# A gated cross-attention and feed-forward block: key products shared between VectorE and ScalarE, and output-weight splits moved

## What was changed

A third of the key products of groups 1 to 3 (every third of each group's 32, ten a group) is copied out by ScalarE. Two pairs of output-weight splits of FIRST stand one head earlier in the programs of ScalarE and VectorE. In a second row with more than two units (steps 10 and 11), the splits stand behind the softmax on ScalarE, and behind softmax and accumulation on VectorE.

```diff
-    return turn[0] in ("K", "L1", "L2") or (turn[0] == "M" and turn[1] == 0)
+    return turn[0] in ("K", "L1", "L2") or (turn[0] == "M" and (turn[1] == 0 or turn in KEYS_BY_ACT))
...
-    return turn[0] in ("C", "M", "L1", "A")
+    return turn[0] in ("C", "M", "L1", "A") and turn not in KEYS_BY_ACT
...
+KEYS_BY_ACT = {turn for sg in range(1, SG) for turn in key_turns(sg)[2::3]}
...
+            def key_product_out(turn):
+                _, sg, h, c2 = turn
+                ps = on(turn)[:, :].rearrange("p (c b m) -> p c b m", c=2, b=BATCH)
+                wait_made(act, turn)
+                act.wait_ge(m_ready, (sg - 1) * MP)
+                nc.scalar.activation(m_raw[:, h, 2 * c2:2 * c2 + 2, :], ps[:, :, 0, :], ACT.Copy)
+                nc.scalar.activation(m_stage[free_stage(act, turn)][:, :, :, :].rearrange("p b c m -> p c b m"),
+                                     ps[:, :, 1:BATCH, :], ACT.Copy).then_inc(act_turn, 1)
...
             def products_out(turns):
                 for turn in turns:
+                    if turn in KEYS_BY_ACT:
+                        key_product_out(turn)
...
-                    if t >= SH - 2 and turn[3] == MC // 2 - 1:
-                        for unit in wo_units(FIRST)[2 * t - 8:2 * t - 6]:
+                    if SH - 3 <= t < SH - 1 and turn[3] == MC // 2 - 1:
+                        for unit in wo_units(FIRST)[2 * t - 6:2 * t - 4]:
                             split_wo_hi(unit)
...
-                for unit in wo_units(WOVEN.get((n, 1), ())):
+                units = wo_units(WOVEN.get((n, 1), ()))
+                long_row = len(units) > WO_RING // 2
+                for unit in units if not long_row else ():
                     split_wo_hi(unit)
...
                 if ahead:
                     split_m_hi(i + 1, 3)
+                for unit in units if long_row else ():
+                    split_wo_hi(unit)
...
-                    elif turn[0] == "M":
+                    elif turn[0] == "M" and turn not in KEYS_BY_ACT:
                         key_product_out(turn)
...
-                    if turn[2] >= SH - 2 and turn[3] == MC // 2 - 1:
-                        for unit in wo_units(FIRST)[2 * turn[2] - 8:2 * turn[2] - 6]:
+                    if SH - 3 <= turn[2] < SH - 1 and turn[3] == MC // 2 - 1:
+                        for unit in wo_units(FIRST)[2 * turn[2] - 6:2 * turn[2] - 4]:
                             split_wo_lo(unit)
...
-                for unit in wo_units(WOVEN.get((n, 1), ())):
+                units = wo_units(WOVEN.get((n, 1), ()))
+                long_row = len(units) > WO_RING // 2
+                for unit in units if not long_row else ():
                     split_wo_lo(unit)
...
                     accumulate(n - 2, 0)
                     accumulate(n - 2, 1)
+                for unit in units if long_row else ():
+                    split_wo_lo(unit)
```

## The computation

```python
x = x + tanh(g_xattn) * xattn(layernorm(x), ctx)     # x: 4 items x 512 tokens x 1024, ctx: 4 x 64 x 1024
x = x + tanh(g_ffn) * ffn(layernorm(x))
# xattn: 32 query heads on 8 groups of keys and values, 128 wide
q = (query @ Wq + bq); k, v = split(kv @ Wkv + bkv)
attn = softmax(q k^T / sqrt(128)); o = attn v; return o @ Wo + bo
# ffn
x1, x2 = split(x @ w12.T + b12); return (silu(x1) * x2) @ w3.T + b3
```

## Where the time went without the edit

| What | Value |
|---|---|
| time, median of 3 (lowest to highest) | 1514.17 us (1512.73 to 1515.05) |
| the profiled execution: its time, its span | 1514.56 us, 1512.7 us |
| TensorE matmuls, busy | 1479.1 us (98%) |
| VectorE, ScalarE, GpSimd, busy | 1078.6 us (71%), 665.8 us (44%), 323.5 us (21%) |
| granted TensorE clock, mean | 0.997 |
| key products out, on VectorE: 128x128 copy, 128x384 copy | 0.29 us, 0.55 us |
| output weights, 128x512: high part on ScalarE, low part on VectorE | 0.62 us, 0.68 us |

### One profiled run, no edit

How to read it: one execution, slowest core, us unless ns; L and a number is a source line. 1 busy time by engine, 2 the same in 40 slices (tenths; PEclk the granted TensorE clock), 3 DMA queues, 4 the chain that set the end, 5 groups by cost and what they waited for, 6 DMA issues and landing times. The chain is left out here.

```text
span 1512.7 us, 19337 instructions
## 1 busy us (share of the span) xinstructions
PE 1479.1 (98%) x6944; PEld 1231.2 (81%) x6944; DVE 1078.6 (71%) x1675; ACT 665.8 (44%) x1026; POOL 323.5 (21%) x380
## 2 busy tenths in 40 slices
PE   9989999999899999999999999999999999999999
PEld 9977878777688888888888888887887888878887
DVE  5547667667578777887778877777776876677664
ACT  5676445445634343343433434335543643363221
POOL 1423323232212322023220232200032024200000
PEclk9999999999899999999999999999999999999999
DMA  9778767666453545246562465515255645475443
GB/s 364 258 262 283 230 203 235 207 230 229 174 179 107 168 162 179 76 99 170 160 179 71 104 166 148 139 56 195 84 188 188 219 126 193 144 289 173 166 166 111
DMA packets 170220, 267.74 MB, mean 177 GB/s; under 512 B 24976, under 2 KB 93712, under 8 KB 167824
## 3 DMA queue, kind: packets, MB, share of 16 engines
q1 hardware_dynamic: 124272, 170.03, 36.9%
q0 software_dynamic: 24064, 79.71, 14.5%
q10 hardware_dynamic: 21792, 16.78, 3.4%
HBM read 169.97 MB, written 96.50 MB: 176 GB/s over the span
## 5 line engine op out<-in xcount | busy, mean ns | idle before, releaser
L992 PE MATMUL ps_o<-v_hi,pt_hi 128*128 128x512 f32 x512 | 205.6, 401 | 2.5 <-DVE m_stage L1584 2.5
L992 PE MATMUL ps_s<-m_hi,x_hi 128*128 128x512 f32 x512 | 201.0, 392 | 0.0
L994 PE MATMUL ps_o<-v_hi,pt_lo 128*128 128x512 f32 x512 | 200.1, 391 | 0.0
L994 PE MATMUL ps_s<-m_hi,x_lo 128*128 128x512 f32 x512 | 199.5, 390 | 0.0
L993 PE MATMUL ps_o<-v_lo,pt_hi 128*128 128x512 f32 x512 | 199.5, 390 | 0.0
L993 PE MATMUL ps_s<-m_lo,x_hi 128*128 128x512 f32 x512 | 199.2, 389 | 0.0
L1303 ACT ACTIVATE pt_hi<-ps_t 128x512 fp32r<-128x512 f32 x64 | 38.1, 595 | 252.9 <-PE ps_t L1093 252.9
L1712 DVE TENSOR_TENSOR l_lo<-l_raw,l_hi 128x512 fp32r<-128x512 f32 x168 | 125.1, 789 | 1.1 <-ACT l_hi L1312 1.1
L1648 DVE TENSOR_TENSOR probs<-ps_s,sbias 128x512 f32<-128x512 f32 x64 | 44.1, 689 | 109.8 <-PE ps_s L994 64.7
L992 PE MATMUL ps_o<-r_hi,l_hi 128*128 128x512 f32 x288 | 112.8, 392 | 5.3 <-DVE c_sb L1831 2.0
L1681 DVE SCALAR_TENSOR_TENSOR acc<-ps_o,tanh_g,acc 128x512 f32<-128x512 f32 x128 | 93.0, 745 | 34.5 <-PE ps_o L994 34.4
(11 more groups left out here) (205 smaller groups left out, 3139.1 us busy)
## 6 DMA issues: line engine op xcount, KB each, us to landing
v_scratch<-v_stage POOLq DMA_DIRECT2D x96, 256.0 KB, 4.1
m_scratch<-m_stage POOLq DMA_DIRECT2D x96, 192.0 KB, 5.1
r_raw<-r_scratch SPq DMA_DIRECT2D x18, 1024.0 KB, 8.5
wo_raw<-wo SPq DMA_DIRECT2D x64, 256.0 KB, 3.2
m_raw<-m_scratch SPq DMA_DIRECT2D x64, 256.0 KB
v_raw<-v_scratch SPq DMA_DIRECT2D x16, 1024.0 KB
l_raw<-w SPq DMA_DIRECT2D x64, 256.0 KB, 3.8
wq_ring<-wq_t SPq DMA_DIRECT2D x48, 256.0 KB, 5.4
```

Of the source, the lines that this page charges most:

```text
L992: pe.matmul(ps, w_hi_ap, m_hi_ap, start=first, stop=False, skip_group_check=resumed)
L994: return pe.matmul(ps, w_lo_ap, m_hi_ap, start=False, stop=final, skip_group_check=resumed)
```

## Timing with the edit

The kernel needs nearly the same time, 0.38% less.

| | Before | After |
|---|---|---|
| time, median (lowest to highest, 6 runs each) | 1513.93 us (1512.29 to 1518.16) | 1508.63 us (1507.86 to 1509.75) |
| the profiled execution: its time, its span | 1514.56 us, 1512.7 us | 1507.86 us, 1506.1 us |
| matmuls, busy | 1479.1 us | 1478.5 us |
| VectorE, ScalarE, busy | 1078.6 us, 665.8 us | 1057.9 us, 684.2 us |

The ratio is 0.9962 (95% interval 0.9950 to 0.9974): faster, by 5.3 us of the medians. The matmuls took nearly as long as before; what changed is above all how long TensorE stood between them. The two profiled executions are 6.7 us apart, more than the medians, as the one after is the fastest of its six.

What follows compares the result with a forecast made beforehand. TensorE, busy 98% of the span and running its program in order, was taken to bound the kernel. The terms -3.2 - 2.4 + 1.5 - 1.5 + 0.5 summed to -5.1 us; predicted 1509.2 us, range 1505.5 to 1513.0.

Steps and rivals of the forecast that it cites:

- The first step of the reasoning: Whole kernel: only TensorE's idle time while later items' products are woven into the attention can change, some 15 us in all.
- Splits of the first part: FIRST, output weights of units 4 to 7 split one head earlier: two 1.80 us TensorE waits shrink, -3.2 us.
- the loads were in before: FIRST: the weight loads for units 4 to 7 had already landed, so 3.2 us of 3.6 us could be won.
- the 0.4 us kept back: FIRST: of the 3.6 us in two TensorE waits, only 3.2 us were taken as won.
- Step 11: Last long second row: splits behind the softmax replace a 6.94 us TensorE wait by about 5 us elsewhere, -2.4 us.
- Step 10: Row before the last long one: splits now follow two accumulations, the second needing the last attention product, +1.5 us.
- Key products (keys times query weights) off VectorE: Groups 1 to 3: bank waits of 2.5 us for staging copies shrink, -1.5 us; ScalarE's splits queue behind key products, +0.5 us.
- The strongest way to the other side: Low clock over the whole last row, ScalarE's key-product waits delaying splits and evictions every step: 1516 us; slower given 0.07.

## Review

### Why the prediction was right

The predicted time was 1509.2 us, by five terms that summed to -5.1 us (from the median of 1514.17 us before that gives 1509.07 us, not 1509.2); 1508.63 us were measured, 5.3 us less than before. The main cause of the gain is where the splits of the output weights stand in the programs of ScalarE and VectorE, and not how busy VectorE is. In the first part (FIRST), TensorE waited 1.80 us ahead of each of two pairs of value products, and now waits 0.48 us once; in the last long second row, that of step 11, a wait of 6.94 us for a bank became one of 4.40 us for weights. With the earlier splits of the first part alone the kernel took 1510.58 us against 1513.40 us, a ratio of 0.9981 (0.9972 to 0.9990); in the whole change that part is worth 3.06 us by TensorE's timeline, and the last long row 3.51 us. The share of the last row rests on the traces: with the long rows changed alone, the loss in step 10 hid most of it (1512.61 us, ratio 0.9993, 0.9984 to 1.0001).

That the sum came so close is in part luck. By the traces the first part gave 0.1 us less than forecast, the key products 0.4 us less and step 10 cost 0.3 us more, while step 11 gave 1.1 us more. The first step of the reasoning, that only some 15 us of TensorE's idle time while products are woven into the attention can be won, was also too narrow: before, TensorE idled 18.0 us in steps 0 to 11, and the 3.6 us of the first part lie ahead of them.

- **Splits of the first part, -3.2 us forecast.** Measured 3.06 us in the whole change and 2.49 us alone. The two waits of 1.80 us went. The step that failed in it is that "the loads were in before": the second load of a pair was not, ScalarE waited 1.42 us for it (1.97 us in the kernel with these splits alone), and TensorE stood 0.48 us (1.03 us) for a bank that ScalarE emptied late, which the forecast had only as the 0.4 us kept back. In ScalarE's timeline after:

```profile
85.28 0.62 ACT L1270 ACTIVATE wo_hi<-wo_raw 128x512 fp32r<-128x512 f32 x1
87.33 0.63 ACT L1270 ACTIVATE wo_hi<-wo_raw 128x512 fp32r<-128x512 f32 x1 [1.42 <-DMA wo_raw<-wo]
```

- **Step 11, -2.4 us forecast.** The mechanism was right: ScalarE no longer waits for a load ahead of the softmax, the accumulations begin 8.4 us after the step's transposition instead of 14.2 us (402.50 - 394.12 and 410.92 - 396.75 us), and TensorE finds no weights after its attention products and idles 4.40 us (about 5 us forecast) in a new place. The term was mis-sized: 3.51 us came. TensorE did its eight products in 411.80 - 404.61 = 7.19 us, where the forecast had allowed about 7.8 us (407.7 to 415.5 us), and it stood 0.6 us less. Part of that is luck: 6.94 - 4.40 = 2.54 us are idle time gone, and the other 1.0 us is the clock. In two more kernels with the same wait of 4.40 us, the one with the long rows changed alone and the one with the whole change but for step 10, the eight products took 7.68 and 8.17 us, and step 11 gained 3.03 and 2.54 us.
- **Step 10, +1.5 us forecast.** A wait of 1.49 us came where it was forecast, for the reason forecast: the splits stand behind an accumulation that waits for the last attention product. In the kernel with the whole change but for step 10 it was gone, and the step took 25.83 us instead of 27.60 us: the late splits cost 1.77 us there.
- **Key products (keys times query weights) off VectorE, -1.5 us and +0.5 us forecast.** The waits for staging copies shrank by 0.8 us, 0.3 us of it in step 10, and not by 1.5 us. ScalarE's copies, at 0.28 us and 0.48 us, are hardly shorter than VectorE's, at 0.29 us and 0.55 us, and four of the five waits are still there, in the same places. In step 1 the weights' high part now queues behind ScalarE's key product, and the wait there grew from 1.06 us to 1.60 us, as forecast. So steps 0 to 9 gained nothing (265.36 and 265.38 us), and of the net 1.0 us only the 0.58 us came that a wait gone in step 10 gives. TensorE's timeline of step 1 before, then after:

```profile
138.55 0.47 PE L992 MATMUL ps_w<-wo_hi,values_hi 128*128 128x512 f32 x1 [1.06 <-DVE wo_lo L1609]
```

```profile
135.33 0.47 PE L993 MATMUL ps_w<-wo_hi,values_hi 128*128 128x512 f32 x1 [1.60 <-DVE wo_lo L1625]
```

  ScalarE's and VectorE's timelines of step 1 after:

```profile
133.50 0.48 ACT L1238 ACTIVATE m_stage<-ps_w 128x384 f32<-128x384 f32 x1
133.87 1.15 ACT L1270 ACTIVATE wo_hi<-wo_raw 128x512 fp32r<-128x512 f32 x2
```

```profile
134.53 1.29 DVE L1625 TENSOR_TENSOR wo_lo<-wo_raw,wo_hi 128x512 fp32r<-128x512 f32 x2 [1.32 <-ACT wo_hi L1270]
```

  Before, the high part was made at 135.56 us, ahead of VectorE's last copies, and VectorE had no wait. Alone, with VectorE 26.4 us less busy, this part made 1512.41 us of 1513.40 us, ratio 0.9994 (0.9986 to 1.0003). The Trainium skill, page "VectorE: DVE Perf Modes", section "Specifications", has ScalarE closer to PSUM and VectorE closer to SBUF. The copies out of PSUM here, 0.48 us on ScalarE against 0.55 us on VectorE, go with that, but no run here shows that the place is the reason.
- **The strongest way to the other side** was that the low clock covers the whole last row, and that ScalarE's waits for key products delay every step, for 1516 us. Neither came: between about three and four of the eight products ran at the low clock in the three traces with the wait of 4.40 us, and steps 0 to 9 took 265.38 us after 265.36 us.

What is not settled: whether the change without its part in step 10 is faster than the change as it stands. The medians are 6.4 us and 5.3 us below those of the kernel before, with intervals that overlap (ratios 0.9946 to 0.9971 and 0.9950 to 0.9974). The wait is gone in the trace, but the low clock in the step after it took more than half of the gain in that execution, which was one of the slower of its five, while the traced execution of the whole change was the fastest of its six.

### What to carry to other kernels

Relieving a busy engine pays where its instruction is the one that ends a wait last. Here 26.4 us off VectorE brought 1.0 us, not told apart from nothing, and moving the splits of twelve units, 0.6 us each on either engine, by a few places in in-order programs brought most of the 5.3 us. Look for work that waits on a DMA and stands ahead of work that is already due, and when it is moved back, ask who needs its result: here the splits belong behind the softmax but not behind an accumulation that itself waits for TensorE. The same move was worth 2.5 to 3.5 us in one step and cost 1.8 us in the step before, so each place is to be judged by its own wait.

### What the runs showed of the hardware

How long TensorE's clock stayed low after a wait differed from trace to trace, even where the wait was the same. Windows of the kernel after (us, busy of each engine, PEclk, DMA share, GB/s; PEclk is the granted clock as a share of full speed): the wait, the low stretch, and the rest of the row.

```profile
400.10:404.60 4.50, 0.11 (x1) 0.03 (x1) 4.43 (x8) 1.59 (x4) 0.00 (x0) 1.00 0.01 4
404.60:408.50 3.90, 3.89 (x10) 3.07 (x11) 2.40 (x4) 1.34 (x3) 0.45 (x1) 0.57 0.00 0
408.50:411.80 3.30, 3.30 (x16) 2.66 (x14) 1.38 (x2) 2.72 (x5) 1.38 (x4) 0.99 0.41 155
```

The same windows of the kernel with the whole change, but with the splits of step 10 ahead of the softmax as before:

```profile
399.10:403.50 4.40, 0.07 (x1) 0.00 (x0) 4.33 (x8) 1.55 (x3) 0.00 (x0) 0.86 0.01 5
403.50:408.00 4.50, 4.43 (x11) 3.50 (x12) 2.46 (x4) 1.40 (x3) 0.51 (x1) 0.50 0.00 0
408.00:411.70 3.70, 3.70 (x15) 3.03 (x14) 1.38 (x2) 2.62 (x5) 1.28 (x4) 0.85 0.44 165
```

After 4.40 us of idling in both, the first began again at full clock (starts 0.24 us apart at 404.91 and 405.15 us) and then fell to the low level of 1.2 GHz. In the second the clock had begun to fall in the wait (0.86 over the wait), and the products began low and stayed there longer: 7.2 us against 8.2 us for the same eight products. These are traces of two kernels, but executions of one kernel differ too: in the five of the second kernel, the mean granted clock of a whole execution went from 0.999 in the one of 1506.12 us to 0.997 in the one of 1508.34 us; where in it the clock was low is not known. At the low level matmuls of 512 columns started 0.43 us apart (407.25 and 407.68 us in the timeline after), at the full one 0.23 us. The Trainium skill, page "TensorE: Matmul & The Clock Gate", section "Wait — 56ns, not 53.3ns?", gives 426.7 ns and about 216 ns for that spacing; the low figure agrees, and the full one here is some 10 ns more, which is what holds for this kernel.
